# Last image of a fused attention and deformable convolution: order of taps, rows and output convolution within a unit

**Trace summary.** How to read it: one execution, slowest core, us unless ns; L and a number is a source line. 1 busy time by engine, 2 the same in 40 slices (tenths; PEclk the granted TensorE clock), 3 DMA queues, 4 the chain that set the end, 5 groups by cost and what they waited for, 6 DMA issues and landing times.

```text
span 6788.4 us, 154502 instructions
## 1 busy us (share of the span) xinstructions
PE 4680.6 (69%) x62102; PEld 2610.4 (38%) x62103; DVE 4301.7 (63%) x5672; ACT 2601.9 (38%) x4591; POOL 4377.8 (64%) x4258
## 2 busy tenths in 40 slices
PE   2344368887888788878888888788878888872100
PEld 2232234444444444444444444444444444442000
DVE  3545467777777777777777777777777774442221
ACT  1111134444444444444444444444444444441001
POOL 2777777777777777777777777777777760000530
PEclk8556579997999899988997899889888987786555
DMA  3122122212221222122212222222221111004127
GB/s 109 28 56 59 34 57 61 63 37 62 60 60 40 65 56 59 45 65 53 60 45 65 54 58 47 65 48 60 51 52 36 36 34 44 21 10 169 48 63 226
DMA packets 343036, 400.88 MB, mean 59 GB/s; under 512 B 78808, under 2 KB 214872, under 8 KB 340952
## 3 DMA queue, kind: packets, MB, share of 16 engines
q1 hardware_dynamic: 206680, 247.23, 12.3%
q0 software_dynamic: 135680, 143.93, 10.0%
HBM read 236.91 MB, written 152.38 MB: 57 GB/s over the span
## 4 chain that ended last, share of the span: by engine, by line
PE 38%; POOL 18%; DVE 17%; issue 10%; DVEq 6%; DMA 6%; ACT 5%; PEldq 1%; SPq 1%; ACTq 0%; PEld 0%; POOLq 0%
POOL big L589 15%; PE ps L1423 11%; PE ps L1445 5%; PE ps L1454 5%; PE ps L1468 4%; PE ps L1330 3%; PE ps L1361 2%; POOL big L610 2%; DVEq L1021 2%; ACT big L739 2%; PE ps L1409 2%; DVE big L1048 2%; DVE big L1020 2%; ACT big L720 2%; PE ps L1479 2%
## 5 line engine op out<-in xcount | busy, mean ns | idle before, releaser
L589 POOL DMA_INDIRECT big<-kv_table,big x4096 | 4228.0, 1032 | 1352.9 <-issue 1244.6
L1423 PE MATMUL ps<-big,cst 32*64 32x256 f32 x18432 | 982.1, 438 | 283.2 <-ACT big L720 136.6
L1048 DVE TENSOR_TENSOR big<-big,ps 128x512 f32<-128x512 f32 x1152 | 722.8, 683 | 629.5 <-PE ps L1423 627.2
L720 ACT ACTIVATE big<-ps 128x512 f32<-128x512 f32 x1152 | 607.1, 597 | 1047.4 <-PE ps L1423 1041.8
L1423 PEld LDWEIGHTS ps<-big,cst 32*64 32x64 f32 x18432 | 529.1, 149 | 845.6 <-issue 789.2
L1445 PE MATMUL ps<-big,wgt 128*128 128x512 f32 x1026 | 634.8, 710 | 0.9 <-issue 0.9
L672 ACT ACTIVATE big<-big 128x1024 f32<-128x1024 f32 x256 | 270.5, 1057 | 902.6 <-DVE big L1014 902.5
L1454 PE MATMUL ps<-big,wgt 128*128 128x512 f32 x1152 | 542.5, 618 | 32.0 <-DVE gm L890 22.3
L984 DVE TENSOR_TENSOR big<-big 128x1024 f32<-128x1024 f32 x256 | 314.2, 1227 | 344.6 <-DMA big<-kv_table,big 324.7
L1468 PE MATMUL ps<-big 64*32 64x144 f32 x16384 | 403.9, 335 | 122.0 <-DVE big L1057 75.9
L1371 PE MATMUL ps<-cst,big 128*128 128x128 f32 x2048 | 330.9, 315 | 215.0 <-ACT big L672 214.7
(11 more groups left out here) (153 smaller groups left out, 6524.6 us busy)
## 6 DMA issues: line engine op xcount, KB each, us to landing
kv_table<-big SPq DMA_DIRECT2D x64, 1024.0 KB, 6.8
big<-kv_table,big POOLq DMA_INDIRECT x4096
big<-x SPq DMA_DIRECT2D x128, 256.0 KB
xn_dram<-big SPq DMA_DIRECT2D x8, 2112.0 KB
y_dram<-big SPq DMA_DIRECT2D x65, 256.0 KB, 2.0
x_dram<-big SPq DMA_DIRECT2D x64, 256.0 KB
big<-y_dram SPq DMA_DIRECT2D x32, 512.0 KB, 4.3
big<-x_dram SPq DMA_DIRECT2D x32, 512.0 KB, 5.5
```

The costliest lines, as they stand in the source:

```text
L589: pool.indirect_dma_start(gat[:, n % GB, s, :], None, kv_entries[m % 2], bass.IndirectOffsetOnAxis(ap=idx[:, j * NS + s:j * NS + s + 1], a ...
L720: act.activation(wide[:, r], ps[:, bank["wide", e * KG + r], :], ACT.Copy).then_inc(wide_ev, 1)
L1048: dve.tensor_tensor(samp.rearrange("p (b m k) s -> p m b k s", b=NB, m=KG)[:, r, b:b + 2, k], wide[:, r].rearrange("p (b s) -> p b s", b=2 ...
L1423: ins = pe.matmul(ps[a * 64:(a + 1) * 64, bank[name, e * KG + r], b * NQ * PP:(b + 1) * NQ * PP] .rearrange("p (q s) -> p q s", s=PP), c(n ...
```

**Old kernel.**

- Time, median of three runs: 6780.57 us (6762.68 to 6794.87)
- Profiled execution's own time: 6790.17 us
- Its span: 6788.4 us
- Mean granted TensorE clock: 0.811 of full
- TensorE matmul busy: 4680.6 us (69%)
- VectorE, ScalarE, GpSimd busy: 4301.7, 2601.9, 4377.8 us
- Chain that ended last: PE 38%, POOL 18%, DVE 17%, issue 10%
- Stacked taps (L1434): 168 matmuls, first at 5702.7 us, last at 6023.9 us
- 5900 to 5952 us: PE busy 46.90 us, clock 0.62; DVE 19.95, ACT 19.19, POOL 0
- 5952 to 6004 us: PE busy 42.80 us, clock 0.91; DVE 26.01, ACT 28.30, POOL 0

**Computes.**

```python
x = x + window_attention(_gn(x), ...)       # layer 0
x = x + _L1_conv_ref(_gn(x), ...)           # layer 1

# layer 1, per image
off = conv3x3(x, w_off) + b_off             # 27 channels: 18 offsets, 9 mask channels
dy, dx, mask = ..., ..., sigmoid(off[18:])
py, px = hh - 1 + ky + dy, ww - 1 + kx + dx
val = bilinear(x, py, px) * mask            # per channel and tap
y = einsum("bckhw,ock->bohw", val, w) + b
out = relu(batchnorm(y) * gamma + beta)     # moments over all images
```

**Patch.** For the quads of the last image except its first (`late`), the stacked taps move from steps 1 to 3 to one place after the last spread (step 5), the rows of the next unit move from steps 10 and 11 to steps 8 and 9, and the output convolution from steps 8 and 9 to steps 10 and 11. The helpers on ScalarE and VectorE (offsets, positions, distances, hats, result, statistics) move with them. Since the hats of the next unit are then written while the values are still read, the values get an area of their own, `vals2`, in the place of the attention's corner weights; one buffer of stacked rows and the tap weights `wo3` move to the area `prep`.

```diff
--- before.py
+++ after.py
@@ -87,8 +87,9 @@
 WSPAN, NWEIGHT = spans(WEIGHT)
 
 
-def order_of(unit, tabs, rows):
-
+def order_of(unit, tabs, rows, late):
+
+    at = 8 if late else 10
     order = []
     for k in range(12):
         if unit and k < 2:
@@ -99,9 +100,9 @@
             order += [("val", 2 * t + a) for t in range(3 * (k - 6), 3 * (k - 5)) for a in range(2)]
         if tabs and k < 8:
             order.append(("tab", k))
-        if rows and k == 10:
+        if rows and k == at:
             order += [("row", m) for m in range(6)]
-        if rows and k == 11:
+        if rows and k == at + 1:
             order += [("row", m) for m in range(6, 12)]
     return order
 
@@ -177,9 +178,9 @@
         offb, sig, posc = (wide[:, k] for k in range(3))
         tiles = part("tiles").rearrange("p (u k) -> p u k", u=2)
         y_sb = part("y")
-        stk = [part("gat")[:, 0:NB * TS * PADW],
-               big[:, at["ks"][0]:at["ks"][0] + NB * TS * PADW]]
-        wo3 = part("w4")[:, 0:3 * CO]
+        stk = [prep[:, 0:NB * TS * PADW], big[:, at["ks"][0]:at["ks"][0] + NB * TS * PADW]]
+        wo3 = prep[:, NB * TS * PADW:NB * TS * PADW + 3 * CO]
+        vals2 = big[:, at["w4"][0]:at["w4"][0] + K2 * UN].rearrange("p (k s) -> p k s", k=K2)
 
         fpad = big[:, 0:PADW * PADW].rearrange("p (h w) -> p h w", w=PADW)
         f0 = PADW * PADW
@@ -293,9 +294,9 @@
 
             return rows[:, bass.ds(n // (W // (2 * WS)) * WS, WS), bass.ds(n % (W // (2 * WS)) * (2 * WS) + w2 * WS, WS)]
 
-        def vals_of(a, q0, q1):
-
-            return vals.rearrange("p k (q a s) -> p a q k s", a=2, s=PP)[:, a, q0:q1]
+        def vals_of(a, q0, q1, late):
+
+            return (vals2 if late else vals).rearrange("p k (q a s) -> p a q k s", a=2, s=PP)[:, a, q0:q1]
 
         def vals_in(bank, q0, q1):
 
@@ -366,7 +367,7 @@
                     banks = [RING + x for x in range(4)] + ([] if attn else list(wider))
                     at = 0 if m == B and q == 0 else at
                     here = plan[m, q] = {}
-                    for kind, i in order_of(unit, tabs, rows):
+                    for kind, i in order_of(unit, tabs, rows, m == B and q > 0):
                         bank = banks[at % len(banks)]
                         at += 1
                         here[kind, i] = (bank, last.get(bank) or wider[bank])
@@ -703,6 +704,8 @@
             def quad(m, q, mid=False):
                 edge, attn, unit, rows, tabs, n = shape(m, q, mid)
                 bank = {task: b for task, (b, _) in plan[m, q].items()}
+                late = m == B and q > 0
+                r0 = 8 if late else 10
                 prep = not mid and m + 1 < B
 
                 def evict_patch(s):
@@ -723,7 +726,7 @@
 
                     q0, q1 = PAIRS[t]
                     act.wait_ge(val_mm, n * NP + (t + 1))
-                    act.activation(vals_of(1, q0, q1), vals_in(bank["val", 2 * t + 1], q0, q1), ACT.Copy).then_inc(val_act, 1)
+                    act.activation(vals_of(1, q0, q1, late), vals_in(bank["val", 2 * t + 1], q0, q1), ACT.Copy).then_inc(val_act, 1)
 
                 def offsets():
 
@@ -762,7 +765,7 @@
                     if unit and k < 2:
                         evict_patch(2 * k)
                         evict_patch(2 * k + 1)
-                    if rows and k == (8 if edge else 7):
+                    if rows and k == (8 if edge else 6 if late else 7):
                         offsets()
                     if unit and k < NE:
                         evict_wide(k)
@@ -784,14 +787,16 @@
                             act.wait_ge(halo_in, 32 * m)
                         for s in range(2):
                             cut_tile(n + 1, 0 if edge else q, s, first=edge and m == 1)
-                    if unit and k == 10:
+                    if unit and not late and k == 10:
                         result()
-                    if rows and k == 10:
+                    if rows and k == r0:
                         for r in range(6):
                             distances(r)
-                    if rows and k == 11:
+                    if rows and k == r0 + 1:
                         for r in range(6, 8):
                             distances(r)
+                    if late and k == 11:
+                        result()
                     if more and k == 11:
                         exponentials(j + 1)
                         own_heads(j + 1)
@@ -1054,7 +1061,7 @@
 
                     q0, q1 = PAIRS[t]
                     dve.wait_ge(val_mm, n * NP + (t + 1))
-                    dve.tensor_copy(vals_of(0, q0, q1), vals_in(bank["val", 2 * t], q0, q1)).then_inc(val_dve, 1)
+                    dve.tensor_copy(vals_of(0, q0, q1, late), vals_in(bank["val", 2 * t], q0, q1)).then_inc(val_dve, 1)
 
                 def places_of():
 
@@ -1133,19 +1140,23 @@
                         pool_windows(m + 1)
                     if unit and k < NE:
                         products(k)
+                    if late and k == 7:
+                        places_of()
                     if unit and k in (6, 7):
                         for i in range(3 * (k - 6), 3 * (k - 5)):
                             evict_values(i)
                     if tabs and k < 8:
                         column(m + 1, (q - 2) * 2 + k // 4, k % 4, bank["tab", k])
-                    if rows and k == (9 if edge else 8):
+                    if rows and not late and k == (9 if edge else 8):
                         places_of()
-                    if unit and k == 10:
+                    if unit and not late and k == 10:
                         stat()
-                    if rows and k == 10:
+                    if rows and k == r0:
                         wide_hats()
-                    if rows and k == 11:
+                    if rows and k == r0 + 1:
                         tall_hats()
+                    if late and k == 11:
+                        stat()
                     if prep and q == 1 and k == 11:
                         offsets_of(m + 1)
                     if more and k % 3 == 0:
@@ -1451,7 +1464,7 @@
 
                 def conv_tap(k):
 
-                    ins = pe.matmul(ps[:, ACC, :], w("wcb")[:, k * P:(k + 1) * P], vals[:, k, :], start=(k == 0),
+                    ins = pe.matmul(ps[:, ACC, :], w("wcb")[:, k * P:(k + 1) * P], (vals2 if late else vals)[:, k, :], start=(k == 0),
                                     stop=(k == K2 - 1))
                     if k == K2 - 1:
                         ins.then_inc(conv_mm, 1)
@@ -1488,6 +1501,7 @@
                     pe.matmul(ps[:, ACC, :], w("wp"), img[mm % 2][:, bass.ds(k * CH, CH)], start=True, stop=True)\
                       .then_inc(proj_mm, 1)
 
+                c0 = 10 if late else 8
                 taps = {} if m == B else {1: 0, 2: 2, 3: 4, 4: 6, 5: 8}
 
                 for k in range(12):
@@ -1502,7 +1516,7 @@
                                 pe.wait_ge(o_out, j)
                             queries(m + wrap, 0 if wrap else q * 4 + (t + 1), j + 1)
                     if k == 0 and (unit or attn and (mid or q >= 2)):
-                        if unit and not (isinstance(n, int) and n == 0):
+                        if unit and not late and n:
                             pe.wait_ge(y_ev, n)
                         if not mid and q == 2 and m + 1 < B or mid and m + 1 < B:
                             pe.wait_ge(os_ready, m + 2)
@@ -1523,17 +1537,18 @@
                             pe.sem_inc(pe_turn, 1)
                         if not edge and k in taps:
                             offset_tap(taps[k])
-                        if m == B and not edge and 1 <= k <= 3:
-                            if k == 1:
-                                pe.wait_ge(rows_in[q % 2], 48 * ((q + 1) // 2))
-                                pe.sem_inc(pe_turn, 1)
-                            offset_taps(k - 1)
                         if k == 0:
                             pe.wait_ge(hy_ready, (n + 1) * NB)
                             pe.sem_inc(pe_turn, 1)
                         spread(k, 1)
                         if not edge and k in taps and k < 5:
                             offset_tap(taps[k] + 1)
+                    if late and k == 5:
+                        pe.wait_ge(y_ev, n)
+                        pe.wait_ge(rows_in[q % 2], 48 * ((q + 1) // 2))
+                        pe.sem_inc(pe_turn, 1)
+                        for i in range(3):
+                            offset_taps(i)
                     if unit and k == 6:
                         pe.wait_ge(samp_ready, (n + 1) * (NE * KG))
                         pe.wait_ge(pat_ev, (n + 1) * 4)
@@ -1555,7 +1570,13 @@
                             pe.wait_ge(off_ev, n + 2)
                             pe.sem_inc(pe_turn, 1)
                         combine(gn_index(0, m + 1))
-                    if unit and k == 8:
+                    if late and k == r0:
+                        pe.wait_ge(pos_ready, n + 2)
```

(13 more changed lines are left out.)

**Effect.** Run time went down by 0.91%.

| | before | after |
|---|---|---|
| Time, median | 6782.77 us (4 runs, 6762.68 to 6794.87) | 6725.42 us (4 runs, 6717.48 to 6731.97) |
| Ratio, 95% interval | | 0.9909 (0.9887 to 0.9932) |
| Span of the profiled execution | 6788.4 us | 6715.7 us |
| Mean granted clock, whole span | 0.811 | 0.822 |
| PE matmul busy, whole span | 4680.6 us | 4596.3 us |

Both profiles have the same number of matmul records (62102), and yet TensorE's busy time fell by 84 us, while its granted clock rose. So the first view to take is that of the granted clock by unit.

The account below looks back on a forecast made before the run. TensorE was taken to set the pace in seven last-image units. Four gains of 5 us and three of 3.4 us made 30 us; less a fifth, this took 6780.57 us to 6757 us, range 6737 to 6783.

Parts of the forecast that it names:

- Where and what bounds: Seven units after the last image's first, roughly 5,690 to 6,060 us: only these change, and TensorE sets their pace.
- The three waits: TensorE idle before spread (1.53 to 2.25 us), convolution (1.06) and value products (2.41) can go: about 5 us a unit.
- What is given back: Three TensorE waits for VectorE reopen where taps left the spreads: 2.0 us a unit, so full-clock units gain about 3.4 us.
- 4 x 5 + 3 x 3.4: Last image's seven units: four gain 5 us each at half clock, three 3.4 us at full clock, together 30 us.
- a denser TensorE may be granted less clock: TensorE in the changed units: one of the reasons for taking a fifth off the summed gain.
- The strongest rival: All seven units at half clock, 51.4 us each, 360 us in all; with a small bank wait 6785 us; no separate chance.
- about 358 now: Present length in us of the last image's seven units, taken as seven times the mean of 51.2 us.

**Why the prediction was wrong.**

The main cause of the gain is TensorE's clock, not its idle time. In the last image's stretch the time at half clock fell from 197 to 20 us, and TensorE's busy time for the same matmuls from 358.1 to 286.1 us, 72.0 of the 78.2 us that the profiled stretch lost. What brought the clock back is, for the most part, the removal of the wait of about 2 us between the patches and the spread behind the output convolution. Three results show it. With the rows put ahead of the convolution alone the kernel took 6727.8 us, against 6725.4 us with the whole change. With that wait filled by useless matmuls and nothing moved it took 6745.9 us against 6789.1 us, and the clock of the whole program was 0.821 to 0.824 in all its runs, against 0.810 to 0.818. And with waits of about 2.2 us put back and TensorE's work left as it is, the kernel with the new order of rows and convolution was no faster than the kernel before (ratio 0.9994), and its clock was back at 0.8155.

Point by point:

- **Where and what bounds.** The prediction put the effect into the seven units behind the last image's first, with TensorE as the limit. That held: the eight stretches between results shrank by 78.2 us, and GpSimd, VectorE and ScalarE had time to spare.
- **The three waits (about 5 us a unit).** The waits named are gone: none is left before the spread (it was 1.53 to 2.25 us), but for the first unit's, none of 2.41 us before the value products, but for the last unit's, which has no taps, none of 1.06 us before the convolution. But idle time in the stretch fell by 6.2 us only (52.1 to 45.9), where the sum had about 30. Of the 20 us ahead of and in the value products 15 came back within them.
- **What is given back (2.0 us a full-clock unit, in the spreads).** This term was too small. Waits for VectorE and ScalarE within the spreads grew from 5.7 to 14.7 us in the stretch, and the second patches of a unit wait 1.3 us for an eviction, 9.1 us in seven units where it was 1.7. A full-clock unit was to gain 3.4 us. One that took 45.93 us has its like in one of 41.40 us, but only 1.5 us of these 4.5 are idle time (7.70 to 6.17); 3.0 are busy time (38.23 to 35.23), which is the clock (0.93 to 1.00). That the size is near 3.4 is luck.
- **The failed step: "4 x 5 + 3 x 3.4", which keeps four units at half clock.** It added 5 us for each of four half-clock units and 3.4 us for each of three others. The sum took the share of half clock as given, and what it allowed for went the other way: "a denser TensorE may be granted less clock". Three of the four long units lost 15.2, 15.0 and 15.3 us (56.32, 56.45 and 56.46 to 41.08, 41.40 and 41.14), not 5 each; the first went from 56.27 to 49.80 with the rows of one unit more in it. The mean clock of the stretch rose from 0.76 to 0.97.
- **The strongest rival, all units at half clock, 6785 us.** It had the clock move the wrong way. Its "about 358 now" also takes as many short units as long ones; with the prediction's own four and three it is 4 x 56.4 + 3 x 45.9 = 363 us, and the rival ends 3 us faster, not slower. The trace of the kernel before did not bear it out either: in the long units TensorE was busy 91% of the time (51.35 of 56.45 us) because it was slow, and each long half-clock stretch began around the end of the rows and the wait behind them.

The Trainium skill (TensorE: Matmul & The Clock Gate, Part 1: The HAM clock gate) says that the array's clock is passed at half or full rate by how busy the engine has lately been. This trace agrees on the two levels: only 0.50 and 1.00 stand in it away from the switches. It agrees in part on the rest: filling a wait raised the clock, but TensorE was also busy for 28.02 of 30 us in a row at 0.50.

Controls with a wait put back: 19.6 us of waits in the kernel after cost 37 us, and 14.2 us of waits in the kernel with the taps between the spreads cost 49 us. A wait here cost 1.9 and 3.5 times its length. In the profile of the first, the stretch grew by 34.6 us, 14.2 of them busy time for the same matmuls, so that part is the clock; for the second it is the lower clock of the timed runs that says so, as its profiled execution cost little more than the waits. The taps' new place is the smaller part: alone it gave 21 us (ratio 0.9978), and on top of the new rows nothing that could be measured (0.9908 without, 0.9909 with).

The profiled stretch lost 78 us and the medians differ by 57. Executions of the kernel before scatter by 42 us (6766.0 to 6807.9 in 20). The profiled one had a mean clock of 0.811 over the whole program, near the lower end of the 0.810 to 0.818 of those 20, so its loss is larger than the usual one. Chance has a hand in single units: in two kernels with the same work for TensorE up to that point, the same unit took 51.2 us at a clock of 0.93 in one profile and 61.8 us at 0.70 in the other. How much of the stretch was at half clock in the unprofiled executions is not known, and the rest of the difference stays open.

**What to carry to other kernels.**

Before adding up removed waits on TensorE, read the granted clock stage by stage. Where identical units differ in length and their clocks differ with them (56.4 us at 0.64, 45.9 us at 0.93), the price of a wait is the wait and what the clock loses behind it. Here the wait to remove was one of about 2 us ahead of small, thin matmuls (32x64 tiles), while one of 2.4 us ahead of the value products could stay. A cheap test is to fill the wait with matmuls of no use: if the kernel gets faster and its granted clock rises, it is the clock.

**What the runs showed of the hardware.**

The clock fell to half and stayed there although TensorE was nearly always busy. The kernel before, around a fall and the rise that ended it (columns as in the first view by stretch): rows until 5898.4, then patches, wait and small spread matmuls at half clock, and full clock again only within the value products.

```profile
5897.00:5898.00 1.00, 1.00 (x5) 0.24 (x2) 0.89 (x1) 1.00 (x3) 0.00 (x0) 1.00 0.18 45
5898.00:5899.00 1.00, 1.00 (x5) 0.65 (x5) 0.04 (x1) 0.93 (x2) 0.00 (x0) 0.79 0.26 100
5899.00:5900.00 1.00, 1.00 (x6) 0.75 (x4) 1.00 (x1) 0.60 (x1) 0.00 (x0) 0.50 0.22 84
...
5938.00:5939.00 1.00, 1.00 (x48) 1.00 (x38) 0.36 (x1) 0.36 (x1) 0.00 (x0) 0.50 0.00 0
5939.00:5940.00 1.00, 1.00 (x61) 1.00 (x49) 0.30 (x2) 1.00 (x3) 0.00 (x0) 0.73 0.08 16
5940.00:5941.00 1.00, 0.93 (x56) 0.51 (x39) 0.87 (x2) 1.00 (x3) 0.00 (x0) 1.00 0.00 0
```

From 5900 to 5930 us TensorE was busy for 28.02 of 30 us, with 32x64 spread tiles and 96x32 taps, at 0.50 throughout. So a busy engine is no proof of a full clock. The fall here comes before the wait, at the end of the rows. With the wait behind it filled, the clock still fell, but for less than 7 us each time, and 44 us at half clock were left of 197. That is measured; why the clock then rises sooner is not shown.
